# Mixtures of experts: slots listed through one-hot matmuls, rows fetched and scattered per tile, the first mixture in 128-row tiles

## What was changed

The slots' contents are found the other way round. Each slot number is split into a high part (which group of 128 slots) and a low part (which row); one-hots of both are made on VectorE, and 34 (17) matmuls of the low one-hot with the high one-hot times the token's number accumulate in PSUM a table that holds for every slot the row that belongs in it. The normed rows go to DRAM once in token order, and GpSimd fetches each tile's rows by that table and scatters each tile's outputs to token order (empty slots to spare rows). The gather at the end becomes plain loads. The router's logits are computed with the router as weights and 512 tokens at a time, and turned. The first mixture uses tiles of 128 rows, 40 of them, each with its own load of the expert's weights; the second keeps tiles of 256. A tile's rows are turned before the last quarter (half) of the tile before, and lifted ahead of its last activation. In the step that follows the first mixture's attention windows the normaliser comes at another place of a loop. The store of zeros to the slots in DRAM goes.

```diff
-TILE = 256
...
-def sorted_tiles(K):
+def sorted_tiles(K, TILE):
...
-    NT = sorted_tiles(K)
+    NT = sorted_tiles(K, TILE)
+    A = TILE // CH
+    NS = A * NT
...
-            for c, (at, n) in enumerate(tokens_of):
-                for x in range(KC):
-                    mm = nc.tensor.matmul(k.ps[7][0:n, c * NE:(c + 1) * NE], k.XN[:, x, at:at + n], WG[:, x, 0:NE],
+            for x in range(KC):
+                for q in range(4):
+                    mm = nc.tensor.matmul(k.ps[6][32 * q:32 * q + 32, 0:512], WG[:, x, :], k.XN[:, x, 512 * q:512 * q + 512],
                                           start=(x == 0), stop=(x == KC - 1))
             mm.then_inc(k.filled, 1)
+            at, n = tokens_of[-1]
+            for x in range(KC):
+                nc.tensor.matmul(k.ps[1][0:n, 0:NE], k.XN[:, x, at:at + n], WG[:, x, 0:NE],
+                                 start=(x == 0), stop=(x == KC - 1))
             for c, (at, n) in enumerate(tokens_of):
+                if c == 4:
+                    pe.wait_ge(k.biased, 1)
+                    for i in range(4):
+                        mm = nc.tensor.transpose(k.ps[7][:, i * 128:(i + 1) * 128], LE[:, i * 128:(i + 1) * 128], k.IDENT[:, :])
+                    mm.then_inc(k.filled, 1)
...
+            for i, part in enumerate(splits):
+                pe.wait_ge(k.marked, i + 1)
+                for r in part:
+                    n = tokens_of[r % NCH][1]
+                    mm = nc.tensor.matmul(k.ps[7][:, 0:NS], LOW[0:n, r, :], IDS[0:n, r, :], start=(r == 0), stop=(r == K * NCH - 1))
+            mm.then_inc(k.inverse, 1)
...
-                if j + 1 < NT:
-                    turn(j + 1)
+                    if q == NF1 - 2 and j + 1 < NT:
+                        turn(j + 1)
...
+            act.wait_ge(k.filled, 1)
+            nc.scalar.activation(LE, k.ps[6][:, :], ACT.Copy).then_inc(k.biased, 1)
...
+            lift(0)
+            for j in range(NT):
                 for q in range(NF1):
+                    if q == NF1 - 1 and j + 1 < NT:
+                        lift(j + 1)
                     n = j * NF1 + q
...
-            nc.vector.tensor_copy(ROW[:, :, :], PF[:, :, :]).then_inc(k.indexed, 1)
...
+            link(nc.vector.tensor_scalar(HL[:, 0], PF[:, :, :], 1.0 / CH, 0.5 / CH - 0.5, ALU.mult, ALU.add))
+            link(nc.vector.tensor_scalar(HL[:, 0], HL[:, 0], SLOT_ROUND, -SLOT_ROUND, ALU.add, ALU.add))
+            link(nc.vector.scalar_tensor_tensor(HL[:, 1], HL[:, 0], -float(CH), PF[:, :, :], ALU.mult, ALU.add))
+            high, low = (HL[:, v].rearrange("p i c -> p (i c)") for v in range(2))
+            for part in splits:
+                some, n = slice(part[0], part[-1] + 1), len(part)
+                link(nc.vector.tensor_tensor(HIGH[:, some], k.ROUTE[:, 209:209 + NS].unsqueeze(1).to_broadcast([CH, n, NS]),
+                                             high[:, some].unsqueeze(2).to_broadcast([CH, n, NS]), ALU.is_equal))
+                nc.vector.tensor_tensor(LOW[:, some], k.ROUTE[:, 209:209 + CH].unsqueeze(1).to_broadcast([CH, n, CH]),
+                                        low[:, some].unsqueeze(2).to_broadcast([CH, n, CH]), ALU.is_equal).then_inc(k.moved, 1)
+                chain[0] += 1
+                ids = k.ROUTE[:, 345 + part[0]:345 + part[0] + n]
+                link(nc.vector.tensor_tensor(IDS[:, some], HIGH[:, some], ids.unsqueeze(2).to_broadcast([CH, n, NS]), ALU.mult))
+                nc.vector.tensor_copy(KM[:, 0:1], IDS[:, part[0], 0:1]).then_inc(k.marked, 1)
+            dve.wait_ge(k.inverse, 1)
+
+            link(nc.vector.tensor_copy(MAPF[:, 2], k.ps[7][:, 0:NS]))
+            if PAIR:
+                link(nc.vector.tensor_scalar(MAPF[:, 0], MAPF[:, 2], T + 0.5, -float(T), ALU.is_gt, ALU.mult))
+                link(nc.vector.scalar_tensor_tensor(MAPF[:, 0], MAPF[:, 0], -1.0, MAPF[:, 2], ALU.add, ALU.add))
+            else:
+                link(nc.vector.tensor_scalar(MAPF[:, 0], MAPF[:, 2], -1.0, None, ALU.add))
+            link(nc.vector.tensor_scalar(MAPF[:, 0], MAPF[:, 0], 0.0, None, ALU.max))
+            nc.vector.tensor_copy(MAP[:, 0], MAPF[:, 0]).then_inc(k.indexed, 1)
+            link(nc.vector.tensor_scalar(MAPF[:, 1], MAPF[:, 2], 0.0, None, ALU.is_equal))
+            link(nc.vector.tensor_tensor(MAPF[:, 1], MAPF[:, 1], k.ROUTE[:, 379:379 + NS], ALU.mult))
+            link(nc.vector.scalar_tensor_tensor(MAPF[:, 1], MAPF[:, 1], -1.0, MAPF[:, 2], ALU.add, ALU.add))
+            nc.vector.tensor_copy(MAP[:, 1], MAPF[:, 1]).then_inc(k.indexed, 1)
...
-            pool.wait_ge(k.zeroed, 16 * (NG + 1))
-            pool.wait_ge(k.indexed, 1)
-            for c, (at, n) in enumerate(tokens_of):
-                pool.wait_ge(k.evicted, c + 1)
-                for i in range(K):
-                    nc.gpsimd.indirect_dma_start(k.SENT, bass.IndirectOffsetOnAxis(ROW[0:n, i, c:c + 1], 0),
-                                                 XT[0:n, c, :], None).then_inc(k.sent, 16)
-            for r in range(3):
-                pool.wait_ge(k.row_out[r], 16 * len(range(r, NT, 3)))
-            for c, (at, n) in enumerate(tokens_of):
-                if c >= 4:
-                    pool.wait_ge(k.combined, c - 3)
-                for i in range(K):
-                    nc.gpsimd.indirect_dma_start(G[0:n, c % 4, i, :], None, k.MADE[0:NT * TILE, :],
-                                                 bass.IndirectOffsetOnAxis(ROW[0:n, i, c:c + 1], 0)).then_inc(k.gathered[c % 4], 16)
+            def fetch(j):
+                if j >= 3:
+                    pool.wait_ge(k.turned, j - 2)
+                for a in range(A):
+                    nc.gpsimd.indirect_dma_start(XS[:, j % 3, a, :], None, k.ROWS[:, :],
+                                                 bass.IndirectOffsetOnAxis(MAP[:, 0, A * j + a:A * j + a + 1], 0)).then_inc(k.fetched[j % 3], 16)
+
+            def send(j):
+                pool.wait_ge(k.out_moved, j + 1)
+                for a in range(A):
+                    nc.gpsimd.indirect_dma_start(k.MADE, bass.IndirectOffsetOnAxis(MAP[:, 1, A * j + a:A * j + a + 1], 0),
+                                                 YT[:, j % 3, a, :], None).then_inc(k.sent[j % 3], 16)
+
+            pool.wait_ge(k.rows_kept, 16 * len(groups))
+            pool.wait_ge(k.indexed, 2)
+            for j in range(3):
+                fetch(j)
+            pool.wait_ge(k.indexed, 3)
+            for j in range(NT):
+                send(j)
+                if j + 3 < NT:
+                    fetch(j + 3)
 
         @block.sync
         def _(sp):
-            def store(j):
-                sp.wait_ge(k.out_moved, j + 1)
-                sp.dma_start(k.MADE[j * TILE:(j + 1) * TILE, :].rearrange("(a p) d -> p a d", p=CH), YT[:, j % 3]).then_inc(k.row_out[j % 3], 16)
-
-            sp.wait_ge(k.zeroed, 16 * (NG + 1))
-            sp.wait_ge(k.indexed, 2)
+            for chunks in groups:
+                sp.wait_ge(k.evicted, chunks[-1] + 1)
+                at, n = tokens_of[chunks[0]]
+                many = len(chunks)
+                sp.dma_start(k.ROWS[at:at + many * n, :].rearrange("(c p) d -> p c d", p=n),
+                             XT[0:n, chunks[0]:chunks[0] + many, :]).then_inc(k.rows_kept, 16)
+            sp.wait_ge(k.zeroed, 16 * NG)
+            sp.wait_ge(k.indexed, 1)
...
-                if j == 0:
-                    sp.wait_ge(k.sent, sent + 16 * K * NCH)
-                if j >= 3:
-                    sp.wait_ge(k.turned, j - 2)
-                sp.dma_start(XS[:, j % 3], k.SENT[j * TILE:(j + 1) * TILE, :].rearrange("(a p) d -> p a d", p=CH)).then_inc(k.row_tile[j % 3], 16)
-                if j >= 3:
-                    store(j - 3)
-            for j in range(NT - 3, NT):
-                store(j)
+            for r in range(3):
+                sp.wait_ge(k.sent[r], scattered[r] + 16 * A * len(range(r, NT, 3)))
+            for g, chunks in enumerate(groups):
+                at, n = tokens_of[chunks[0]]
+                many = len(chunks)
+                for i in range(K):
+                    sp.dma_start(G[0:n, chunks[0]:chunks[0] + many, i, :],
+                                 k.MADE[i * T + at:i * T + at + many * n, :].rearrange("(c p) d -> p c d", p=n)).then_inc(k.returned[g], 16)
...
-        experts_sorted(nc, k, "swiglu", 2, k.WG1, None, d["experts1"], 3072, 4)
+        experts_sorted(nc, k, "swiglu", 2, k.WG1, None, d["experts1"], 3072, 4, 128)
...
-        experts_sorted(nc, k, "gelu", 1, k.WG3, k.BG3[:, :], d["experts3"], 5 * D + KC, 2)
+        experts_sorted(nc, k, "gelu", 1, k.WG3, k.BG3[:, :], d["experts3"], 5 * D + KC, 2, 256)
```

More of the change, by code:

```diff
@@ L1263, in sb @@
             return st.enter_context(nc.sbuf_tensor(f"{name}_{k.mixtures}", shape, dt))
+        BIG = sb("moe_shared", [CH, K * NCH * D])
+        LE = BIG[:, 0:512]
+        LOW = BIG[:, 0:K * NCH * CH].rearrange("p (n q) -> p n q", q=CH)
```

(65 more changed lines are left out.)

42 lines of the change are left out of this document (18 added, 24 removed).

## What the kernel has to compute

```python
# first mixture: top 2 of 8, SwiGLU, hidden size 512
logits = jnp.einsum('bsd,de->bse', x, Wg)
top_vals, top_idx = jax.lax.top_k(logits, 2)
probs = jax.nn.softmax(top_vals, axis=-1)
weights = jnp.einsum('bsk,bske->bse', probs, jax.nn.one_hot(top_idx, 8))
for e in range(8):
    u = jnp.einsum('bsd,dh->bsh', x, W1[e])
    v = jnp.einsum('bsd,dh->bsh', x, W2[e])
    y = jnp.einsum('bsh,hd->bsd', u * jax.nn.sigmoid(u) * v, W3[e])
    out = out + y * weights[..., e][..., None]
...
# second mixture: top 1 of 8, GELU, hidden size 256
probs = jax.nn.softmax(x_flat @ Wg + bg, axis=-1)
assignments = jnp.argmax(probs, axis=-1)
h = jax.nn.gelu(jnp.einsum('nd,edh->neh', x_flat, W1) + b1[None], approximate=False)
eo = jnp.einsum('neh,ehd->ned', h, W2) + b2[None]
out = (jnp.take_along_axis(probs, assignments[:, None], axis=1)
       * jnp.take_along_axis(eo, assignments[:, None, None], axis=1)[:, 0, :])
```

## Baseline

| what | before |
|---|---|
| time, median of 3 (lowest to highest) | 2759.19 us (2752.42 to 2768.14) |
| the profiled execution: its time, its span | 2764.44 us, 2761.9 us |
| TensorE busy, share of the span | 2266.1 us, 82% |
| VectorE busy | 1600.3 us, 58% |
| ScalarE busy | 1248.5 us, 45% |
| GpSimd busy | 651.6 us, 24% |
| mean granted TensorE clock | 0.895 of full speed |

### One profiled run, no edit

One profiled execution on the slowest core, in us unless ns is written; L12 is line 12 of the kernel. 1 busy time (PEld: TensorE's weight loads), 2 busy tenths in 40 slices (PEclk: granted clock), 3 DMA queues, 4 the chain that ended last, 5 costly groups with the idle time before them and its releaser, 6 DMA issues. The chain is left out here.

```text
span 2761.9 us, 46619 instructions
## 1 busy us (share of the span) xinstructions
PE 2266.1 (82%) x18482; PEld 1685.8 (61%) x18482; DVE 1600.3 (58%) x2913; ACT 1248.5 (45%) x2260; POOL 651.6 (24%) x507
## 2 busy tenths in 40 slices
PE   8888999788799999829999377676598996999565
PEld 6777777544488888618887155454476543676453
DVE  1777776479466565411111359898766854898201
ACT  2676666434455455211111258878533403454222
POOL 0676666200000000040000511111000002786202
PEclk9999999799899999759999679898688998999687
DMA  6000000075000000134553200000121000000055
GB/s 202 1 1 2 1 2 1 35 206 120 1 1 2 1 2 2 48 142 157 179 183 130 66 1 9 16 9 17 40 72 33 4 1 1 2 2 2 29 179 159
DMA packets 63954, 142.16 MB, mean 51 GB/s; under 512 B 9034, under 2 KB 46252, under 8 KB 59900
## 3 DMA queue, kind: packets, MB, share of 16 engines
q1 hardware_dynamic: 58940, 126.41, 15.2%
q0 software_dynamic: 4800, 12.79, 1.4%
HBM read 96.57 MB, written 42.60 MB: 50 GB/s over the span
## 5 line engine op out<-in xcount | busy, mean ns | idle before, releaser
L179 POOL TENSOR_TENSOR normed_x<-ln_centred,ln_rstd 128x832 f32<-128x832 f32 x27 | 52.6, 1949 | 1035.1 <-ACT ln_rstd L168 1035.1
L1823 ACT ACTIVATE w_inner<-w_inner 128x1040 f32<-128x1040 f32 (+31 forms) x256 | 212.9, 871 | 22.7 <-DVE w_inner L1901 15.9
L299 PE MATMUL banks<-normed_x,weights_a 128*128 128x260 f32 x768 | 209.4, 399 | 5.8 <-PEq L202 5.8
L380 PE MATMUL banks<-normed_x,weights_a 128*128 128x260 f32 x768 | 199.8, 406 | 2.3 <-PEq L202 2.3
L1531 DVE TENSOR_TENSOR tile_hidden<-tile_act,banks 128x256 f32<-128x256 f32 x96 | 40.5, 421 | 275.0 <-ACT tile_act L1409 275.0
L1714 PE MATMUL banks<-w_inner,attn_logit_weights 128*32 128x260 f32 (+25 forms) x2048 | 131.8, 386 | 74.7 <-ACT w_inner L1823 74.5
L1896 DVE SCALAR_TENSOR_TENSOR w_inner<-w_as,pos_term,w_bs 128x520 f32<-128x520 f32 (+31 forms) x256 | 157.2, 624 | 25.9 <-ACT w_bs L1793 22.4
L1344 PE MATMUL banks<-tile_x,weights_b 128*128 128x256 f32 x600 | 144.7, 392 | 19.8 <-issue 19.8
L380 PEld LDWEIGHTS banks<-normed_x,weights_a 128*128 128x128 f32 x768 | 144.8, 198 | 26.4 <-issue 2.5
L1714 PEld LDWEIGHTS banks<-w_inner,attn_logit_weights 128*32 128x32 f32 x2048 | 94.0, 125 | 103.5 <-ACT w_inner L1823 92.3
L299 PEld LDWEIGHTS banks<-normed_x,weights_a 128*128 128x128 f32 x768 | 133.5, 192 | 22.7 <-issue 5.9
(11 more groups left out here) (344 smaller groups left out, 5506.7 us busy)
## 6 DMA issues: line engine op xcount, KB each, us to landing
weights_b<-in_experts SPq DMA_DIRECT2D x16, 1536.0 KB, 6.6
skewed_weights<-weights_b SPq DMA_DIRECT2D x8, 1576.2 KB
weights_third<-in_experts SPq DMA_DIRECT2D x8, 1536.0 KB, 6.7
tile_rows<-expert_rows_in SPq DMA_DIRECT2D x40, 256.0 KB, 6.8
expert_rows_out<-tile_out SPq DMA_DIRECT2D x40, 256.0 KB, 5.4
wo_weights<-skewed_weights SPq DMA_DIRECT2D x32, 264.1 KB
weights_b<-in_experts SPq DMA_DIRECT2D x11, 641.0 KB, 4.7
patches<-in_patches SPq DMA_DIRECT2D x8, 768.0 KB, 10.5
```

What stands on the lines that cost most here:

```text
L179: nc.gpsimd.tensor_tensor(dst[:, :, cols[t]], XC[:, t], RB[:, t % 2].unsqueeze(1).to_broadcast([128, KC, FT]), ALU.mult).then_inc(k.normed, 1)
L299: mm = nc.tensor.matmul(bank[:, 0:GT], k.WQKV[:, c, at:at + 128], k.XN[:, c, g * GT:(g + 1) * GT], start=(c == 0), stop=(c == KC - 1))
L380: mm = nc.tensor.matmul(lin[n % 2][:, r, 0:GT], k.WQKV[:, c, at:at + 128], k.XN[:, c, g * GT:(g + 1) * GT], start=(c == 0), stop=(c == KC ...
L1823: nc.scalar.activation(inner, inner, ACT.Gelu).then_inc(k.gelu0, 1)
```

## Measured

Change in run time: -3.3%.

The changed kernel takes 2669.19 us (median; 2655.49 to 2678.21) where the kernel before takes 2757.18 (the median of four executions): a ratio of 0.967, 95% interval 0.962 to 0.972. The profiled execution took 2678.21 us, with a span of 2676.4 us and a mean granted clock of 0.901 (0.895 before).

A forecast was written before the change was run, and what follows sets the result against it. Serial edges around a TensorE loop were taken to bound both mixtures; savings of 30 + 11 + 2 + 11 = 54 us off 2759, less some contention, gave 2710 us, range 2682 to 2752.

The forecast's parts named there:

- fronts and tails: Edges of both mixtures: first mixture saves 30 us in front and 11 at the tail, second about 15 and 4.
- the first mixture's loop: Forty tiles of 128 rows at 7.0 us, 281 us against 283 before: no gain, 2 us in the sum.
- the second mixture's loop: 16 tiles in 95 us lose about 8, as four indirect issues, 5 us, join one tile's output to later rows.
- the sum: Whole kernel: 30 + 11 + 2 + 11 = 54 us off 2759, less some contention: 2710 us.
- 5 forecast: First mixture's front, router: the wide router matmul saves about 5 us.
- 25 forecast: First mixture's front, way to the first tile: one-hots, inverse matmuls, map and first fetch take 26 us instead of 50.8.
- the price of a 128-column matmul: First mixture's loop: a 128-column instruction costs 0.15 us, from four transposes in 0.60, instead of half of 0.222.
- the idle time: First mixture's loop: the lift bubble of 0.7 us a tile goes.
- the DMA share, 77%: First mixture's loop: weight traffic of 1.8 MB per 7 us makes DMA busy near 77%, against 51% before.
- it should just fit: First mixture's loop: the heavier weight traffic of small tiles, with DMA busy near 77%, still fits.

## Review

### Why the prediction was wrong: right way, three terms mis-sized or missed

The forecast was 2710 us (2682 to 2752); the kernel takes 2669, 88 us under the one before. In the profiled execution the gain has four parts: the fronts and tails of the two mixtures (72 us), the first mixture's loop (31 us), a moved line in another stage (22 us), less 35 us that the second mixture's loop lost. Only the first stood in the sum about as it turned out. Against the sum the traces differ by 12 us more gained at fronts and tails, 29 in the first loop and 22 at the moved line, and by 27 more lost in the second loop and 4 elsewhere.

**Fronts and tails: right.** The forecast was that one-hots and inverse matmuls would take the place of serial row scatters, and plain loads that of the gathers. It said 30 and 11 us for the first mixture and 15 and 4 for the second; the traces show 31.1, 13.2, 21.2 and 6.3. At the first front the split fits as well: from the router's start to the last matmul of the routing 14.1 us instead of 22.2 (8 saved, 5 forecast), from there to the first tile 27.8 instead of 50.8 (23 saved, 25 forecast). In the second mixture the first of these two steps gave more than half: 14.6 us instead of 26.2, and 18.9 instead of 28.4. So of the 72 us some 20 come from the shorter routing step, in which the router's matmuls went from 14.1 to about 3.5 us, 33 from the way to the first tile's rows, and 20 from the tails. These figures are read from the two traces; no run undid any of them alone, so their causes are argued, not shown.

**The first mixture's loop: the price of a 128-column matmul was wrong.** The forecast priced it at 0.155 us (0.15 by a row of four transposes shown as 0.60 us), and so found 7.0 us for a tile and 281 us for forty: no gain. That step failed: in the trace a row's busy time runs past the start of the next instruction, and the pace is in the starts. Four transposes in the loop, shown as 0.60 us, are followed by the next matmul after 0.43 us (0.108 each), and sixteen matmul instructions of 128 columns, each with its own weight load, after 1.79 us (0.112 each, against 0.216 at 256 columns). The Trainium skill says the same in general: by "TensorE: Matmul & The Clock Gate", section "Step-by-step: what each phase is for", one matmul's drain overlaps the next one's fill, so a stream runs at its columns while a single one shows the drain as well; the 0.60 and 0.43 us agree. With the starts a small tile is 32 x 0.112 + 8 x 0.216 + 2 x 0.108 = 5.5 us, or 221 us for forty. The loop took 255.9 us: of the 35 between, 19.8 are waits for rows, and no run takes the other 15 apart.

Two runs take the 31 us apart. (To turn a tile's rows is to transpose them on TensorE; to lift them is ScalarE's copy of the result out of PSUM, for which the next matmul waits.) With tiles of 256 rows and all else of the change the loop took 263.9 us; with the next tile's turn and lift put back behind the tile as well, 286.1 us, which is the loop before (286.6). So 22 us come from turning and lifting the next tile's rows early, which takes away 24 TensorE idle times of 0.73 us (17.6 us) and, by an estimate from the rows, the 0.17 us ahead of each by which the row of transposes outlasts their pace (4 us); and only 8 us come from the small tiles. The forecast counted the idle time but let the wrong matmul price eat it.

**What small tiles could not keep.** They also shorten the time in which a tile's rows must arrive: TensorE waited 19.8 us in 25 waits for fetched rows. The forecast of the DMA share, 77%, was right (0.75), and "it should just fit" was not: what was late was not the bandwidth but the issue of the fetch, which stood behind a scatter in GpSimd's order. With the fetch issued first the same loop took 241.8 us and TensorE waited for no rows. But it then waited 10.7 us, eleven times, for the expert's weights, at a DMA share of 0.80: the weights that small tiles load more often did not quite fit either. Large tiles waited for neither in their 263.9 us, so by an estimate from these two loops small tiles are worth 22 us with the fetches in the right order, and 8 as the change has them.

**A line outside the mixtures: missed.** The change also moves the normaliser of the attention windows in VectorE's loop, which has one step for each of 32 lags (offsets between two positions), from behind step 25 to behind step 30. The forecast gave it nothing, without a reason. At step 25 VectorE reached the normaliser before ScalarE had finished the exponential it reads, and stood: eight waits, 31.6 us in all. What VectorE computes behind it feeds ScalarE's activations, and ScalarE waited for that too, more often than with the normaliser at step 30 (before, then after):

```profile
ACT w_inner L1823 <- DVE w_inner L1901: 15.9, 26, 1.4
...
ACT w_inner L1895 <- DVE w_inner L1973: 4.2, 5, 1.4
```

At step 30 one wait of 2.0 us for the exponential is left, and the stage takes 374.5 us instead of 396.5. With the line put back in the changed kernel the stage takes 393.8 us; with the line moved alone in the kernel before it takes 377.1. Either way the line is worth 19.3 of the 22.0 us. The wait's row was in the trace of the kernel before.

**The second mixture's loop: the mechanism was right, the size four times too small.** The forecast saw that four indirect issues would stand between one tile's output and a later tile's rows, and charged 8 us. It cost 35. The chain in the timeline of the changed kernel:

```profile
2529.69 0.69 DVE L1585 TENSOR_TENSOR tile_buffers<-banks,weights_b 128x512 f32<-128x512 f32 x1 [13.71 <-PE banks L1385]
...
2531.17 1.00 POOL L1624 DMA_INDIRECT expert_rows<-tile_buffers,slot_map_int  x1 [7.86 <-DVE tile_buffers L1585]
2532.47 0.99 POOL L1624 DMA_INDIRECT expert_rows<-tile_buffers,slot_map_int  x1 [0.30 <-issue]
...
2533.76 0.99 POOL L1618 DMA_INDIRECT tile_buffers<-normed_rows,slot_map_int  x1 [0.30 <-issue]
2535.05 0.96 POOL L1618 DMA_INDIRECT tile_buffers<-normed_rows,slot_map_int  x1 [0.30 <-issue]
...
2540.32 1.12 PE L1355 MATMUL banks<-identity,tile_buffers 128*128 128x128 f32 x4 [6.67 <-DMA tile_buffers<-normed_rows,slot_map_int]
...
2546.45 0.69 DVE L1585 TENSOR_TENSOR tile_buffers<-banks,weights_third 128x512 f32<-128x512 f32 x1 [12.07 <-PE banks L1385]
```

The window of those last four transposes (length; busy PE, PEld, DVE, ACT, POOL; clock, DMA share, GB/s):

```profile
2540.30:2541.40 1.10, 1.08 (x5) 1.08 (x6) 0.00 (x0) 0.00 (x0) 0.87 (x1) 0.50 0.46 127
```

A tile's output is moved at 2529.69; 1.5 us later GpSimd starts two scatters and then two fetches (2531.17 to 2536.01); the rows land 4.3 us after that; TensorE, idle for 6.7 us, turns them at 2540.32, and the output move two tiles on comes at 2546.45. This round of 16.8 us carries two tiles, 8.4 us a tile, against 5.8 before (92.3 / 16); over the whole loop it is 8.0. The forecast's 8 us had no working beside it. What it left out was, for one, that the whole chain lies open: also the landing of 4.3 us, and TensorE's own work up to the next output, which cannot start before. For another, the clock: after the wait the same four transposes are shown as 1.12 us instead of 0.60, at a granted clock of 0.50 (1.2 GHz); over the loop the mean is 0.80 where it was 0.93, and the same 320 instructions keep TensorE busy for 83.9 us instead of 73.2. With the fetch issued ahead of the scatter, and nothing else changed, the loop took 86.1 us at a clock of 0.92, and the whole kernel 2619.1 us, 0.9485 of before.

The earlier turn has a share in the loss. It puts TensorE's wait for the next tile's rows ahead of the second half of the tile in hand, so that tile's output, and the scatter and fetch behind it, wait as well. In the run with large tiles in the first mixture and the turn put back behind the tile in both, the second loop took 120.7 us, in a single execution, instead of 127.7.

**Main cause, stated outright.** The change gains 85.5 us of span. 72 us go at the edges of both mixtures, where the serial scatters and gathers and most of the router's matmul time are gone; this is read from the traces and shown by no run of its own. 31 us go in the first mixture's loop, because the next tile is turned and lifted early (22 us) and the tiles are smaller (8 us). 22 us go in the windows stage, 19 of them because VectorE no longer waits for an exponential. Against this stand 35 us of the second mixture's loop, where fetches queue behind scatters, and 4 us elsewhere that no part of the change explains. The forecast missed by its matmul price and the unread line; that it did not miss by more is luck, because the loss in the second mixture, which it made too small, took 27 us of that back.

### What to carry to other kernels

Take an instruction's price from the distance between starts, not from the busy time of a short burst, which runs past the next start. Go through every hunk of a diff, the smallest too, and look up the wait that stands at its line: an engine that stands at one early wait, as VectorE did here, also starves those that it feeds. Where one queue issues both the loads for later tiles and the stores of earlier ones, put the load first where its buffer allows; behind the store the load is tied to the output of a tile, and a chain appears that no bandwidth figure shows.

### What the runs showed of the hardware

An fp32 weight load of 128x128 for every 128-column instruction cost next to nothing: PEld was busy 220 of the 255.8 us of the first loop, and in a burst instructions still started every 0.112 us, against half of 0.216 us at 256 columns.

A stage that no edit touched (the output of the attention windows, 1728 TensorE instructions) took 128.3 us at a granted clock of 0.83 in the profiled execution of the changed kernel, and 115.4 us at 0.94 in that of the kernel with the normaliser put back. So a difference of less than some 13 us between the whole times of two single executions says little here; stages have to be compared with themselves.
